# A four-layer decoder on eight cores: the last mixture's gate and value products taken once for two batch rows instead of once for each

## The edit

In the last mixture alone, the gate and the value product, Silu and VectorE's product are made once for both streams, on 256 columns. The transposed inputs and hidden values of both streams lie side by side in one buffer for that. All these instructions stand in the program of the second stream, whose first product waits for the inputs of both. A step's gate and value products fill one PSUM bank, and six banks rotate in place of three for each stream. Output products, gates and gated additions stay separate for each stream. `TURNS` and `HUMS` are other lists over the whole kernel (shortened here); the 203 places of each stream held 57 and 36 ones and now hold 37 and 60.

```diff
--- before.py
+++ after.py
@@ -139,6 +139,11 @@
     return dict(f_psum=steps, sg_ready=steps, f_ready=steps, ye_psum=n, acc=n - 1)
 
 
+def BOTH_EXPERTS(n, hidden):
+    steps = n * hidden // 128
+    return dict(both_psum=steps, both_sg=steps, both_ready=steps, ye_psum=n, acc=n - 1)
+
+
 LOW_AT = WAT["L0a_w1"][0]
 ONE = dict(s_psum=1, s_max=1, s_sub=1, p_ready=1, s_sum=1, s_rec=1, s_nrm=1, pt_psum=1, pt_ready=1)
 PER = {
@@ -159,7 +164,7 @@
                                      kv_ready=2, o_psum=1, o_recip=2, o_ready=1)),
     "L3_xattn": merged(LNT, dict(s_psum=1, s_max=1, s_sub=1, p_ready=1, s_sum=1, s_rec=1, pt_psum=1, pt_ready=1, y_psum=1, x_done=1,
                                   c_psum=4, c_ready=4)),
-    "L3_ffn": merged(LNT, EXPERTS(E3, F3), dict(r_psum=1, r_step=6, step_done=1, exp_ready=1, x_done=1)),
+    "L3_ffn": merged(LNT, BOTH_EXPERTS(E3, F3), dict(r_psum=1, r_step=6, step_done=1, exp_ready=1, x_done=1)),
 }
 BLOCKS = list(PER)
 NAMES = sorted({k for d in PER.values() for k in d})
@@ -178,30 +183,28 @@
 V_BIAS = ["L0x", "L1a", "L1x", "L2a"]
 
 
-TURNS = [[0, 6, 1, 1, 2, 1, 5, 2, 1, 6,
...
-
-HUMS = ['00000100001000000011011001111010100010110000000100001011111100100000101001110000000000011100000000000000000001000110110111111000100000000001000000010100000000001100111000000100000000000000000100010110000',
-        '00000100000000100010010100000000000000000000001011001101001000000000010001000000000000000000000000000000000000000000001000000000011010000000000000001000001100001001000111001011001010000000000001100101010']
+TURNS = [[0, 7, 8, 2, 8, 1, 1, 2, 1, 1,
...
+
+HUMS = ['00000100000001000000100001101100100000000000010010000100000000000000000011000000100010000000000000000100000000000000010000000100110100000000000000000000010000011001000001001101110000000000001010010001110',
+        '00000000011000000101010011011110100000010100000001011100101100001000100110000010000000000000100000000001010001000000111111110000001000000000100000000001110000011100100010000100101100000000011010111001010']
 
 
 HUM_START = 8
@@ -269,6 +272,10 @@
         x_all = sb("x", [128, NB * D])
         ctxT_all = sb("ctxT", [128, NB * SC])
         gate_half = sb("gate_half", [128, 64])
+        xnT_all = sb("xnT", [128, NB * S])
+        hT_all = sb("hT", [128, NB * 8 * S])
+        hT_both = hT_all[:, :].rearrange("p (e b s) -> p e b s", e=2, b=4)
+        sg_both = sb("sg_both", [128, 3 * NB * S])[:, :].rearrange("p (i s) -> p i s", i=3)
         ps = ctx.enter_context(nc.psum_tensor("ps", [128, 8, 512], F32))
 
         def w(name, a=0, b=None):
@@ -325,8 +332,8 @@
                 self.gates = own("gates", 8)[:, :]
                 self.xn, self.xm, self.xs, self.on, self.v_const = [
                     own(n, D)[:, :] for n in ("xn", "xm", "xs", "on", "v_const")]
-                self.xnT, self.xmT, self.qT, self.kT, self.oT = [
-                    own(n, S)[:, :] for n in ("xnT", "xmT", "qT", "kT", "oT")]
+                self.xnT = un(xnT_all, i)
+                self.xmT, self.qT, self.kT, self.oT = [own(n, S)[:, :] for n in ("xmT", "qT", "kT", "oT")]
                 self.rope = own("rope", 2 * S)[:, :].rearrange("p (a s) -> p a s", a=2)
                 self.st, self.mv, self.rstd = own("st", 9)[:, :], own("mv", 2)[:, :], own("rstd", 1)[:, :]
                 self.st_twice = own("st_twice", 9)[:, :]
@@ -350,7 +357,7 @@
                 self.kT8 = wide[:, at:at + 8 * SC].rearrange("p (b k) -> p b k", b=8)
                 self.v8 = wide[:, at + 8 * SC:at + 8 * SC + HX * DX]
 
-                self.oT8 = own("hT", 8 * S)[:, :]
+                self.oT8 = hT_all[:, i * 8 * S:(i + 1) * 8 * S]
                 self.hT = self.oT8.rearrange("p (e b s) -> p e b s", e=2, b=4)
                 self.sg = own("sg", 2 * S)[:, :].rearrange("p (i s) -> p i s", i=2)
                 self.val = own("val", 2 * S)[:, :].rearrange("p (i s) -> p i s", i=2)
@@ -1008,6 +1015,103 @@
                     nc.scalar.copy(z.gT[0:E0, :], z.bank[3][0:E0, S:2 * S]).then_inc(z.sem["pt_ready"], 1)
                     yield
 
+        def both_gv(j):
+
+            bank = streams[j // 3 % NB].bank[j % 3]
+            return bank[:, 0:NB * S], bank[:, NB * S:2 * NB * S]
+
+        def both_out_pe(pe, m, at, z, i):
+
+            e, b = i // m.nb, i % m.nb
+            if b == 0:
+                pe.wait_ge(*(at("acc", e) if e >= 1 else at("r_step", 1)))
+            pe.wait_ge(*streams[-1].at(m.name)("both_ready", i + 1))
+            ins = nc.tensor.matmul(z.bank[3][:, 0:D], un(hT_both[:, e % 2, b, :], z.i), m.weights(i, "out"), start=(b == 0),
+                                   stop=(b == m.nb - 1))
+            if b == m.nb - 1:
+                ins.then_inc(z.sem["ye_psum"], 1)
+
+        def both_pe(pe, at, z, m):
+            yield from hums(z, 0, 5)
+            flip_pe(pe, at, z, z.xn)
+            yield
+            yield from hums(z, 3, 2)
+            pe.wait_ge(*at("xnT_ready", 1))
+            nc.tensor.matmul(z.bank[3][:, 0:m.ne], z.xnT, w(m.logits_w), start=True, stop=True).then_inc(z.sem["r_psum"], 1)
+            yield
+            if z is not streams[-1]:
+                for i in range(m.steps):
+                    both_out_pe(pe, m, at, z, i)
+                    yield
+                return
+            for other in streams[:-1]:
+                pe.wait_ge(*other.at(m.name)("xnT_ready", 1))
+            for j in range(m.steps):
+                if j >= 6:
+                    pe.wait_ge(*at("both_ready", j - 5))
+                gate_ps, value_ps = both_gv(j)
+                nc.tensor.matmul(gate_ps, m.weights(j, "gate"), xnT_all[:, :], start=True, stop=True)
+                nc.tensor.matmul(value_ps, m.weights(j, "value"), xnT_all[:, :], start=True, stop=True).then_inc(z.sem["both_psum"], 1)
+                yield
+                if j >= m.nb and j % m.nb >= 1:
+                    both_out_pe(pe, m, at, z, j - m.nb - 1)
+                    yield
+                    if j % m.nb == m.nb - 1:
+                        both_out_pe(pe, m, at, z, j - m.nb)
+                        yield
+            for i in range(m.steps - m.nb, m.steps):
+                both_out_pe(pe, m, at, z, i)
+                yield
+
+        def both_act(act, at, z, m):
+            flip_act(act, at, z, z.xnT)
+            yield
+            act.wait_ge(*at("r_step", 3))
+            nc.scalar.activation(z.router[:, 3, :], z.router[:, 0, :], ACT.Tanh,
+                                 bias=z.router_max[:, 0:1]).then_inc(z.sem["exp_ready"], 1)
+            yield
+            if z is not streams[-1]:
+                return
+            for j in range(m.steps):
+                gate_ps, _ = both_gv(j)
+                act.wait_ge(*at("both_psum", j + 1))
+                if j >= 3:
+                    act.wait_ge(*at("both_ready", j - 2))
+                nc.scalar.activation(sg_both[:, j % 3, :], gate_ps, ACT.Silu).then_inc(z.sem["both_sg"], 1)
+                yield
+
+        def both_dve(dve, at, z, m):
+            x_stats_dve(dve, at, z)
+            yield
+            normed_dve(dve, at, z, z.x, z.xn)
+            yield
+            gates = l3_gates_dve(dve, at, z)
+            if z is not streams[-1]:
+                yield from gates
+                yield
+                for e in range(m.ne):
+                    gather_dve(dve, m, at, z, e)
+                    yield
+                return
+            for j in range(m.steps):
+                e, b = j // m.nb, j % m.nb
+                if j < 4:
+                    for _ in islice(gates, 1):
+                        yield
+                dve.wait_ge(*at("both_sg", j + 1))
+                if b == 0 and e >= 2:
+                    for each in streams:
+                        dve.wait_ge(*each.at(m.name)("ye_psum", e - 1))
+                _, value_ps = both_gv(j)
+                nc.vector.tensor_tensor(hT_both[:, e % 2, b, :], sg_both[:, j % 3, :], value_ps,
+                                        ALU.mult).then_inc(z.sem["both_ready"], 1)
+                yield
+                if b == m.nb - 1 and e >= 1:
+                    gather_dve(dve, m, at, z, e - 1)
+                    yield
+            gather_dve(dve, m, at, z, m.ne - 1)
+            yield
+
         def l0_gates_dve(dve, at, z):
             dve.wait_ge(*at("r_psum", 1))
             first_max_dve(dve, at, z, 0, z.bank[3][:, 0:E0], 0, 0, z.gates)
@@ -1809,8 +1913,8 @@
             return tuple(lambda eng, at, z, run=run: run(eng, at, z, c) for run in (heads_pe, heads_act, heads_dve, heads_pool))
 
         def mixture_programs(m):
-            return tuple(lambda eng, at, z, run=run: run(eng, at, z, m) for run in (mixture_pe, mixture_act, mixture_dve)) + (
-                one_norm_pool,)
+            runs = (both_pe, both_act, both_dve) if m.name == "L3_ffn" else (mixture_pe, mixture_act, mixture_dve)
+            return tuple(lambda eng, at, z, run=run: run(eng, at, z, m) for run in runs) + (one_norm_pool,)
 
```

(6 more changed lines are left out.)

## The computation

```python
x = x + _L3_ffn_ref(_layernorm(x, axis=-1), L3_ffn_wg, L3_ffn_w1, L3_ffn_w3, L3_ffn_w2)

def _L3_ffn_ref(hidden_states, wg, w1, w3, w2):
    router_logits = x @ wg.T
    probs = jax.nn.softmax(router_logits, axis=-1)
    topk_w, topk_idx = jax.lax.top_k(probs, 2)
    topk_w = topk_w / jnp.sum(topk_w, axis=-1, keepdims=True)
    expert_w = jnp.sum(jax.nn.one_hot(topk_idx, E, dtype=x.dtype) * topk_w[..., None], axis=1)
    h1 = jnp.einsum('th,eih->tei', x, w1)
    h3 = jnp.einsum('th,eih->tei', x, w3)
    y = jnp.einsum('tei,ehi->teh', jax.nn.silu(h1) * h3, w2)
    out = jnp.einsum('te,teh->th', expert_w, y)
```

## Baseline

| what | before |
|---|---|
| time, median of 3 runs | 245.08 us (244.78 to 245.12) |
| the profiled execution: its own time | 244.96 us |
| its span on the slowest core (core 3) | 243.2 us |
| spans of all eight cores | 242.3 to 243.2 us |
| mean granted TensorE clock of the cores | 0.993 to 1.000 |
| TensorE busy over the span | 95% |
| TensorE busy from 192 to 200 and from 224 to 232 us | 7.81 and 8.00 us of 8.00 |
| VectorE, ScalarE busy from 224 to 232 us | 4.56 and 2.84 us of 8.00 |

### Its profile

One profiled execution on the slowest core, in us unless ns is written; L12 is line 12 of the kernel. 1 busy time (PEld: TensorE's weight loads), 2 busy tenths in 40 slices (PEclk: granted clock), 3 DMA queues, 4 the chain that ended last, 5 costly groups with the idle time before them and its releaser, 6 DMA issues.

```text
span 243.2 us, 5749 instructions; the slowest of 8 cores (242.3 to 243.2 us)
## 1 busy us (share of the span) xinstructions
PE 229.8 (95%) x2169; PEld 175.6 (72%) x2169; DVE 162.4 (67%) x538; ACT 140.3 (58%) x402; POOL 39.6 (16%) x92
## 2 busy tenths in 40 slices
PE   7989899999999999799999999889999998989996
PEld 3456467899999985475787645546887874759995
DVE  5275996656876658977853456988599245667555
ACT  3555573678878925786845334856258565326331
POOL 3063500000000011003013231001434320110000
PEclk9999999999999999999999999899999999999999
DMA  6999999600000029200000000000000000000000
GB/s 135 331 304 334 324 312 332 224 0 0 3 1 4 0 65 375 81 3 3 3 4 0 3 0 0 0 3 0 4 0 3 0 3 0 1 0 4 0 3 22
DMA packets 3921, 17.52 MB, mean 72 GB/s; under 512 B 563, under 2 KB 1459, under 8 KB 3126
## 3 DMA queue, kind: packets, MB, share of 16 engines
q1 hardware_dynamic: 3894, 17.16, 21.9%
HBM read 17.02 MB, written 0.13 MB: 71 GB/s over the span
## 4 chain that ended last, share of the span: by engine, by line
PE 67%; DVE 18%; ACT 4%; issue 4%; DMA 3%; POOL 2%; SPq 1%; DVEq 0%; ACTq 0%; POOLq 0%
PE ps L960 9%; PE ps L934 9%; PE ps L961 9%; PE ps L548 5%; PE ps L540 4%; DVE smx L619 4%; DVE p L623 3%; PE ps L430 3%; DMA small<-in_small 3%; PE ps L442 2%; PE ps L1419 2%; PE ps L506 2%; POOL rstd L411 2%; PE ps L1407 2%; PE ps L1172 1%
## 5 line engine op out<-in xcount | busy, mean ns | idle before, releaser
L411 POOL TENSOR_TENSOR rstd<-mv,neghalf 128x1 f32<-128x1 f32 x34 | 18.7, 551 | 146.5 <-DVE mv L407 140.7
L960 PE MATMUL ps<-xnT,w_all 128*128 128x128 f32 x192 | 37.9, 279 | 0.0
L961 PE MATMUL ps<-xnT,w_all 128*128 128x128 f32 x192 | 37.1, 275 | 0.0
L934 PE MATMUL ps<-w_all,hT 128*128 128x128 f32 x192 | 30.2, 276 | 0.0
L960 PEld LDWEIGHTS ps<-xnT,w_all 128*128 128x128 f32 x192 | 29.2, 192 | 0.9 <-issue 0.4
L961 PEld LDWEIGHTS ps<-xnT,w_all 128*128 128x128 f32 x192 | 29.1, 192 | 0.0
L1000 ACT ACTIVATE sg<-ps,gate_half 128x128 f32<-128x128 f32 x64 | 24.1, 377 | 8.6 <-PE ps L961 8.1
L430 PE MATMUL ps<-zeros_bf 128*128 128x512 bf16 x93 | 28.5, 382 | 0.0
L934 PEld LDWEIGHTS ps<-w_all,hT 128*128 128x128 f32 x192 | 25.6, 192 | 0.4 <-DVE acc L1105 0.4
L1058 DVE SCALAR_TENSOR_TENSOR hT<-sg,val 128x128 f32<-128x128 f32 x64 | 16.8, 287 | 11.3 <-ACT val L1001 11.0
L1001 ACT ACTIVATE val<-ps,cols 128x128 f32<-128x128 f32 x64 | 24.2, 379 | 0.0
(11 more groups left out here) (307 smaller groups left out, 432.4 us busy)
## 6 DMA issues: line engine op xcount, KB each, us to landing
w_all<-in_w SPq DMA_DIRECT2D x4, 1536.0 KB, 17.9
w_all<-in_w SPq DMA_DIRECT2D x1, 3076.0 KB, 11.0
w_all<-in_w SPq DMA_DIRECT2D x1, 2048.0 KB, 30.3
w_all<-in_w SPq DMA_DIRECT2D x5, 256.0 KB, 22.8
w_all<-in_w SPq DMA_DIRECT2D x1, 768.0 KB, 27.8
w_all<-in_w SPq DMA_DIRECT2D x1, 512.0 KB, 6.4
wide_bias<-in_wide_bias SPq DMA_DIRECT2D x1, 384.0 KB, 7.0
wt<-in_qw SPq DMA_DIRECT2D x1, 384.0 KB, 23.1
```

What stands on the lines that cost most here:

```text
L411: nc.gpsimd.tensor_tensor(z.rstd, z.mv[:, 1:2], neghalf[:, :], ALU.pow).then_inc(z.sem["rstd"], 1)
L934: ins = nc.tensor.matmul(z.bank[3][:, 0:D], z.hT[:, e % 2, b, :], m.weights(i, "out"), start=(b == 0), stop=(b == m.nb - 1))
L960: nc.tensor.matmul(gate_ps, m.weights(j, "gate"), z.xnT, start=True, stop=True)
L961: nc.tensor.matmul(value_ps, m.weights(j, "value"), z.xnT, start=True, stop=True).then_inc(z.sem["f_psum"], 1)
```

## Timing with the edit

Run time went up by 2.1%.

| what | before | after |
|---|---|---|
| time, median of 3 runs | 245.08 us | 250.54 us (250.07 to 250.58) |
| ratio to before | | 1.0214, 95% interval 1.0184 to 1.0244 |
| the profiled execution: time, span of its slowest core | 244.96, 243.2 us | 250.07, 248.3 us (core 6) |
| its spans, all cores | 242.3 to 243.2 us | 245.0 to 248.3 us |
| its mean granted TensorE clock by core | 0.993 to 1.000 | 0.983 or 0.984 on cores 4 to 7, 0.993 to 1.000 on cores 0 to 3 |

The kernel became 2.1% slower, 5.46 us. Time and span of the slowest core differ by 1.8 us in both kernels.

What follows compares the result with a forecast made beforehand. It took TensorE to bound the kernel where the change acts: -0.5 + 1.3 - 0.6 = +0.2 us, with a 0.3 us gain leaned to from the new order, gave 245.0 us, no change; 8 chances in 10 between 243.4 and 246.4 us.

Steps and rivals of the forecast that it cites:

- Halving the instruction count of ScalarE and VectorE is worth nothing: Last mixture, from about 218 us: TensorE bounds it, ScalarE and VectorE have slack, so their halved instruction count gains nothing itself.
- Wide products save 0.5 us: Last mixture's gate and value products: a pair costs 0.445 us before, 0.43 us after; 32 pairs save about 0.5 us.
- Waiting for both inputs costs 1.3 us: Mixture start: three steps' useful products, about 1.3 us from 218.03 us, must wait for the second stream's input at 219.32 us.
- 0.4 to 0.8 us of that come back by the new order and by the six banks: Mixture start and smaller gaps: earlier second-stream input by the new order, plus six rotating banks, return 0.4 to 0.8 us.
- The tail stays: Mixture end: eight output products, 2.07 us, still follow the last value product and cover the longer Silu and VectorE product.
- The new order and the four more matmuls on zeros over the whole kernel: Whole kernel: priced by no row, either way by half a microsecond or more; leaned to a gain of 0.3 us.
- The way to the other side: Mixture start: TensorE idle until 219.3 us, later Silu table load; 1.3 us lost, 0.5 saved, about 246.1 us; slower 0.34.

## Afterwards

### Why the prediction was wrong

It forecast no change (245.0 us, between 243.4 and 246.4 us); the kernel took 250.54 us.

The main cause on the core that sets the time is the fall of TensorE's granted clock in the last mixture, which the prediction did not consider at all: it priced every product at full clock. In the changed kernel's profiled execution the four cores of one die fell from 1.00 to 0.81 at about 226.7 us, 5.6 us after their first wide product, and stayed there to the end. A product then takes 0.53 us in place of 0.43 us, and core 6 had a span of 248.3 us where core 0 of the same execution, at full clock, had 245.0 us: 3.3 us. The second cause is the later start of the mixture, by the new order and by the wait for both inputs: it makes a core that keeps full clock 2.4 us longer than before, 245.0 in place of 242.6 us.

With everything as changed but each product on 256 columns made as two on 128, none of 32 cores had a mean clock under 0.99 (12 of 24 in the changed kernel) and the kernel took 248.49 us, 2.05 us less. That is less than 3.3 us because the narrow pairs cost 0.4 us, and because the slowest cores are then those with a short stretch at half clock, about 1 us longer than the rest. With the new order kept out of the kernel up to the mixture and the wide products kept, 18 of 40 cores were under 0.99; so the new order is not needed for the fall. In all eight runs with wide products on real data back to back at least two cores were under 0.99; in the eight runs with the new order and narrow products there was none. Three variants on two other chips fit in: the joint mixture in the order of before with narrow products (3 of 32 cores), the wide products with zeros as moving data (0 of 16), and the wide products with a small filler matmul ahead of each (1 of 32). As none of the experiments ran the wide products on real data back to back on those chips, that the data and the spacing decide is likely but less firmly shown than that the width did.

The Trainium skill, "TensorE: Matmul & The Clock Gate", Part 1, describes a peak-current limiter that holds a die at 13/16 of the clock under dense products on several of its cores, with a delay of microseconds, and that all-zero operands do not trip. This case agrees in the level (0.81), in the delay (about 5 us), and in the zeros, although only one operand of each product was zero here. It differs in one point: the kernel before ran its last mixture on all eight cores at 1.00 in its profiled execution, and only 3 of 176 cores over its 22 runs beside the others were under 0.99. What exactly sets the fall off the runs do not show, only that about half of the cores (30 of 64) had it with the wide products back to back.

Step by step:

- "Halving the instruction count of ScalarE and VectorE is worth nothing": right. TensorE was busy 100% of the mixture's middle before and after.
- "Wide products save 0.5 us": right at full clock. A wide product takes 0.43 us and a narrow pair 0.45 us, and the kernel with narrow pairs ended about 0.4 us later on a core at full clock. What failed is that the step took the full clock for granted: at 0.81 a wide product takes 0.53 us.
- "Waiting for both inputs costs 1.3 us": measured 1.60 us, as the first product stands 0.30 us behind the second input where it stood 1.30 us ahead.
- "0.4 to 0.8 us of that come back by the new order and by the six banks": this step failed in both halves. The new order does not bring the second stream's input forward but 1.83 us back, from 218.79 to 220.62 us on core 0, and the first stream's by 2.87 us. The prediction read the matmuls on zeros ahead of the mixture as slack that a new order could use, without a row that said so. With the order of before put back up to the mixture, the first wide product started 1.7 us earlier. And there were no gaps for six banks to close: on core 0 before, TensorE was busy 19.99 of the 20.00 us from 217.5 us on.
- What the mixture gained from its first product on: it is 1.02 us shorter, of which about 0.4 us are the wide products. Most of the rest is work that moved and not a gap that closed: the second stream's transpose and logits product stood between the first products before (six products, 1.3 us of work, took 1.86 us there) and stand ahead of them now.
- "The tail stays": right, 2.07 us before and 2.20 us after at full clock.
- The new order and the four more matmuls on zeros over the whole kernel, "a gain of 0.3 us": a loss of 1.83 us by then.
- The way to the other side, 246.1 us by the wait and a later table load: the wait was real, and it was too little. At full clock everywhere the kernel would have taken at least about 246.8 us (245.0 us of span and 1.8 us), already outside the range.

The rows on the gaps are these, core 0 of the kernel before (stretch and length, then the busy us and instructions of TensorE, of its weight loads, of VectorE, ScalarE and GpSimd, the clock, DMA share and GB/s):

```profile
217.50:221.00 3.50, 3.49 (x31) 3.14 (x29) 1.68 (x9) 2.45 (x8) 0.15 (x1) 1.00 0.00 0
221.00:237.50 16.50, 16.50 (x148) 16.50 (x149) 10.57 (x49) 6.50 (x28) 0.00 (x0) 1.00 0.01 1
```

How large each part is in the time cannot be added up exactly, as the slowest of eight cores counts, and as single cores are longer for reasons of their own. With the mixture of before in the new order the clock was 1.00 in the mixture, and the time was still 249.12 us, 4.0 us over the kernel before beside it. These are 3.1 us on a typical core at full clock (245.7 against 242.6 us) for the new order and the start behind the second input, and single cores beyond that, by a stretch at half clock or, on one core, by first products that took 1.06 us in place of 0.59 us. With the order of before put back and the wide products kept, the time was 249.76 us, or 250.11 us over the three runs that its ratio counts, only 0.4 to 0.8 us less than the changed kernel: the clock fell anyway, and in the profiled execution the slowest core needed 3.6 us for its last stores in place of 1.9 us. With both the order and the width put back it was 247.97 us, 3.0 us over before: 0.8 us on cores at full clock, and the rest single cores at a lower clock.

### What to carry to other kernels

When TensorE runs without gaps on all cores, look at the granted clock before pricing a denser sequence of products: 3% less time for each product went with 19% less clock on about half of the cores here. Joining two streams for the sake of engines that have slack buys nothing and makes the critical engine wait for the later of two inputs (1.60 us here). Look for the time at which both are there, and count the useful work done before it. A new instruction order for the whole kernel is a change by itself and belongs in its own measurement.

### What the runs showed of the hardware

- There are three levels of the granted clock in these runs: 1.00, 0.81 (in the last mixture, to the end, all four cores of a die in both profiled executions that showed it; in the unprofiled ones the mean clocks point to fewer cores of a die at times) and 0.50 (for three to four microseconds, on single cores). In the changed kernel core 2 had the third from 158 us, in an attention block, and core 0 with the same program did not:

```profile
158.00:161.00 3.00, 3.00 (x19) 2.52 (x18) 1.73 (x8) 1.46 (x5) 0.00 (x0) 0.50 0.00 0
```

```profile
158.00:161.00 3.00, 2.90 (x27) 1.79 (x19) 2.54 (x10) 1.71 (x6) 0.00 (x0) 1.00 0.00 0
```

- Such a stretch lowers a core's mean clock to 0.993 and lengthened its span by 0.8 us in the kernel before (243.4 against 242.6 us in the median), by 1.4 us here (246.4 against 245.0 us), and by 1.7 us where it fell on the start of the mixture (245.2 against 243.5 us, in the joint mixture with narrow products in the order of before). In the two kernels with the new order and no core under 0.99, 9 and 10 of 32 cores had such a mean clock, and in the kernel before 15 of 176. With eight cores of which the slowest counts, three times in ten is enough to have it in nearly every run; all eight runs of those two kernels had it.
- The end of a core's span can hang on its last stores. Two stores of 64 KB took 1.5 or 1.6 us in the median from issue to landing on most cores, and 2.0 to 2.7 us on ten of the 24 cores in the three profiled executions with wide products and no filler (one core of the changed kernel, five in the order of before, four with zeros), at full and at lower clock; such a core ended up to about 2 us later. In the other five profiled executions no core had it. The cause is open.
- On one core the first 16 score products took 1.06 us each where seven others took 0.59 us, while its granted clock was recorded as 1.00: product durations are worth a look beside the clock.
